# A three-layer interaction tower: one more tile per layer contracted in split form, two loads moved in the queue's order, and the low weights made later

## What was changed

Three things. Tile 12 of layers 1 and 2 is split, its low part made by VectorE, so that both tiles of the pair (12, 13) are split: 18 split tiles a block where there were 16. `x0a` and the first four tiles of `x0b` for block `b+2` (`heads`) are issued, in the second half of the body, ahead of that half's repeated rows, and in the first half ahead of the last pair's repeated rows, behind the write of the new block; before, both stood behind all repeated rows. The low weights are made behind layer 0's last product in the prologue, in the order stacked tiles, then split tiles from the last one down, and ScalarE waits only for those whose raw weights lie in `direct01`. With the other set of split tiles the weights are loaded in more pieces, by the function `steps`.

```diff
 SPLIT = {0: {},
-         1: {1: "pool", 3: "dve", 5: "pool", 7: "pool", 9: "pool", 11: "dve", 13: "pool", 15: "pool"},
-         2: {1: "pool", 3: "dve", 5: "pool", 7: "pool", 18: "dve", 9: "pool", 11: "pool", 13: "pool"}}
+         1: {1: "pool", 3: "dve", 5: "pool", 7: "pool", 9: "pool", 11: "dve", 12: "dve", 13: "pool", 15: "pool"},
+         2: {1: "pool", 3: "dve", 5: "pool", 7: "pool", 18: "dve", 9: "pool", 11: "pool", 12: "dve", 13: "pool"}}
...
-            def one_half(run, i, turned):
+            def one_half(run, i, turned, written):
                 b = run.b0 + i
-                for at, (n, g) in enumerate(zip(run.find(2, i), GROUPS[2])):
+                if written:
+                    sp.wait_ge(s_prod, run.products(run.find(0, i + 1)[-1]))
+                    heads(b + 2)
+                groups = list(zip(run.find(2, i), GROUPS[2]))
+                for at, (n, g) in enumerate(groups):
+                    if at + 1 == len(groups) and turned is not None:
+                        write_stage(turned, 1)
+                        sp.wait_ge(s_dram, turned * 128 + 32)
+                        heads(b + 2)
                     sp.wait_ge(s_prod, run.products(n))
                     for t in g:
                         load_x0rep(b + 1, t)
                     if turned is not None and at == STAGE_AT:
                         write_stage(turned, 0)
-                if turned is not None:
-                    write_stage(turned, 1)
-                    sp.wait_ge(s_dram, turned * 128 + 32)
             with nc.Fori(0, BT - 1, engines=[mybir.EngineType.SP], hint_back_edge=True) as bt:
                 run = Run(body, bt)
-                one_half(run, 0, bt + 1)
-                heads(bt * 2 + 2)
+                one_half(run, 0, bt + 1, False)
                 rest_of_x0b(bt * 2 + 2, run, 2)
-                one_half(run, 1, None)
-                heads(bt * 2 + 3)
+                one_half(run, 1, None, True)
                 rest_of_x0b(bt * 2 + 3, run, 3)
             run = Run(tail, BT - 1)
-            one_half(run, 0, None)
+            one_half(run, 0, None, False)
...
-            act.wait_ge(s_wlow, N_LOW)
+            act.wait_ge(s_wlow, max(len(cut_at) - N_CUT, 0))
...
             def low_weights():
                 dve.wait_ge(s_whigh, N_HIGH)
-                for l, t in tiles_of("split"):
+                for l, t in tiles_of("stack"):
+                    dve.tensor_tensor(w_stack_low[:, w_at[l, t], :], raw(l, t, MAPS),
+                                      w_stack[0:MAPS, w_at[l, t], :].bitcast(F32), ALU.subtract).then_inc(s_wlow, 1)
+                for l, t in sorted(tiles_of("split"), key=cut_at.get, reverse=True):
                     r = ROWS[l][t]
                     dve.tensor_tensor(w_low[0:r, w_at[l, t], :], raw(l, t, r),
                                       w_high[0:r, w_at[l, t], :].bitcast(F32), ALU.subtract).then_inc(s_wlow, 1)
-                for l, t in tiles_of("stack"):
-                    dve.tensor_tensor(w_stack_low[:, w_at[l, t], :], raw(l, t, MAPS),
-                                      w_stack[0:MAPS, w_at[l, t], :].bitcast(F32), ALU.subtract).then_inc(s_wlow, 1)
...
-                    if run.prologue and n == 2:
+                    if run.prologue and n == len(GROUPS[0]):
                         low_weights()
```

## The computation

```python
x0 = e            # (512, 39, 16), gathered from 39 tables
xk = e
for W, b in ((w0, b0), (w1, b1), (w2, b2)):
    z = relu(einsum('bhd,bkd,hks->bsd', x0, xk, W) + b[None, :, None])   # s = 128
    if not last:
        xk = z[:, :64, :]; direct.append(z[:, 64:, :])
    else:
        direct.append(z)
z = concatenate(direct, axis=1).sum(-1)
h = relu(concatenate([z, dense_ctx], 1) @ W_top1 + b_top1)
h = relu(h @ W_top2 + b_top2)
y = h @ W_top3
```

## Baseline

| | |
|---|---|
| median of 3 runs | 700.14 us (697.03 to 702.07) |
| the profiled execution's own time | 699.18 us |
| its span | 697.4 us |
| TensorE busy (matmul) | 664.3 us, 95% |
| VectorE busy | 566.4 us, 81% |
| GpSimd, ScalarE busy | 403.1 us, 242.9 us |
| moved by DMA | 121.02 MB, mean 174 GB/s |
| VectorE idle ahead of layer 0's products, for `x0b` | 32.0 us in all |

### One profiled run, no edit

The page is one execution under the profiler, slowest core; times in us unless marked ns, Lnnn a source line. Parts: engine busy times, 40 slices in busy tenths (PEclk is TensorE's granted clock), DMA queues, the critical chain, the costliest instruction groups (busy, mean ns, idle before and its releaser), DMA issues.

```text
span 697.4 us, 7619 instructions
## 1 busy us (share of the span) xinstructions
PE 664.3 (95%) x2047; PEld 372.7 (53%) x2047; DVE 566.4 (81%) x339; ACT 242.9 (35%) x314; POOL 403.1 (58%) x239
## 2 busy tenths in 40 slices
PE   6677999999999999999999999999999999999996
PEld 5533544655455555655455555555555546554554
DVE  7664949987899989987898889997899969984560
ACT  1223323441352425241453227240634145323421
POOL 6573986568589784578559974443444415450440
PEclk9777999999999999999999999999999999999998
DMA  7699965995399937986499739985599539940000
GB/s 205 168 243 230 233 211 123 236 253 162 107 233 234 239 91 182 236 209 175 124 230 233 195 86 218 243 205 177 138 239 242 170 82 234 239 114 0 0 1 2
DMA packets 51018, 121.02 MB, mean 174 GB/s; under 512 B 11391, under 2 KB 23001, under 8 KB 50886
## 3 DMA queue, kind: packets, MB, share of 16 engines
q1 hardware_dynamic: 43463, 115.88, 67.0%
q0 software_dynamic: 4320, 1.11, 1.7%
q10 hardware_dynamic: 3212, 3.77, 1.7%
HBM read 118.17 MB, written 4.91 MB: 177 GB/s over the span
## 4 chain that ended last, share of the span: by engine, by line
PE 69%; DVE 8%; DMA 8%; issue 5%; SPq 5%; POOL 2%; ACTq 1%; ACT 1%; DVEq 0%; POOLq 0%
PE banks L1115 65%; DVE prod L1015 5%; DMA x0b<-x_dram 4%; SPq L520 3%; DMA w_rows<-in_L_rec_w_dram 2%; POOL low L624 2%; DVE low L968 1%; DVE low L964 1%; PE banks L1221 1%; DMA x_dram<-turned 1%; ACTq L466 1%; POOL emb L611 1%; PE banks L1215 1%; PE banks L1214 1%; SPq L491 1%
## 5 line engine op out<-in xcount | busy, mean ns | idle before, releaser
L1115 PE MATMUL banks<-prod,w_whole 128*128 128x512 f32 (+1 forms) x928 | 429.3, 599 | 12.4 <-DVE prod L1015 12.4
L1015 DVE TENSOR_TENSOR prod<-x0rep,banks 128x2048 f32<-128x2048 f32 (+1 forms) x161 | 357.4, 2267 | 29.9 <-PE banks L1115 10.7
L624 POOL TENSOR_TENSOR low<-prod,high 128x1024 fp32r<-128x1024 f32 x96 | 239.5, 2497 | 216.6 <-ACT high L795 144.6
L1115 PEld LDWEIGHTS banks<-prod,w_whole 128*128 128x128 f32 (+1 forms) x928 | 176.2, 192 | 180.1 <-issue 157.7
L795 ACT ACTIVATE high<-prod 128x1024 fp32r<-128x1024 f32 x128 | 134.7, 1057 | 233.8 <-DVE prod L1015 196.9
L611 POOL DMA_INDIRECT emb<-in_tbl_dram,ids_sb x135 | 162.8, 1206 | 54.4 <-issue 38.5
L1115 PE MATMUL banks<-high,w_high 128*128 128x512 f32 x256 | 128.9, 584 | 0.0
L1015 DVE TENSOR_TENSOR prod<-x0b,x0a 117x2048 f32<-117x2048 f32 (+1 forms) x28 | 67.8, 2427 | 33.0 <-DMA x0b<-x_dram 32.0
L1115 PE MATMUL banks<-low,w_high 128*128 128x512 f32 x256 | 89.0, 429 | 3.2 <-POOL low L624 2.0
L1115 PE MATMUL banks<-high,w_low 128*128 128x512 f32 x256 | 80.6, 396 | 0.0
L1115 PEld LDWEIGHTS banks<-high,w_high 128*128 128x128 f32 x256 | 48.9, 191 | 58.7 <-issue 55.6
(11 more groups left out here) (79 smaller groups left out, 182.5 us busy)
## 6 DMA issues: line engine op xcount, KB each, us to landing
x0rep<-x_dram SPq DMA_DIRECT2D x312, 256.0 KB, 10.6
x0b<-x_dram SPq DMA_DIRECT2D x49, 468.0 KB
x0a<-x_dram SPq DMA_DIRECT2D x7, 468.0 KB
emb<-in_tbl_dram,ids_sb POOLq DMA_INDIRECT x135
x_dram<-turned SPq DMA_DIRECT2D x24, 78.0 KB
w_cols<-in_L_rec_w_dram ACTq DMA_DIRECT2D x1, 760.5 KB
w_rows<-in_L_rec_w_dram ACTq DMA_DIRECT2D x1, 760.5 KB
w_whole<-in_L_rec_w_dram SPq DMA_DIRECT2D x1, 576.0 KB
```

Source lines behind the costliest of these rows:

```text
L624: pool.tensor_tensor(low[:, g.low_slot[k], :], prod[:, g.slot + k, :], high[:, g.high_slot[k], :].bitcast(F32), ALU.subtract).then_inc(s_l ...
L1015: dve.tensor_tensor(dst, in0, in1, ALU.mult).then_inc(s_prod, 1)
L1115: mm = pe.matmul(z[l][:, cols], weights, data[:, cols], start=start, stop=stop)
```

## Timing with the edit

The edit cost 1.1% of the run time.

The changed kernel took 707.5 us (703.1 to 712.3) beside 701.1 us of the kernel before on the same chip: a ratio of 1.011, with a 95% interval of 1.006 to 1.016. It is slower by 1.1%, where 1% faster was forecast. Its profiled execution took 703.9 us, with a span of 702.1 us. Ratios in this document leave out executions in a slow state, medians don't.

A forecast was written before the change was run, and what follows sets the result against it. The prediction took TensorE to bound the kernel (busy 75.79 of 78 us in the loop body's first pass). Its terms, 5.2 + 0.5 + 1 = 6.7 us saved, gave 693.5 us, between 689 and 698.

The forecast's parts named there:

- 5.2 us of TensorE work saved by the split: Tile 12 split in layers 1 and 2: 15 tiles that count, each 0.35 us less TensorE, 5.2 us.
- 0.5 us by the later low weights: First layers: TensorE's 2.93 us wait for the product behind the low weights goes, but only 0.5 us reaches the end.
- 1 us by the earlier loads: x0a and x0b sooner: VectorE's waits for x0b go; TensorE has only 2.2 us idle in that pass; 1 us counted.
- VectorE has some 9 us to spare, and still fits: Loop body's first pass: VectorE busy 68.79 of 78 us, so one or two more low subtractions per half, 3.5 us, fit.
- the prediction's own counter-case: Three halves writing a new block: last pair's repeated rows 4 us late each, 12 us lost, 705.5 us; no separate chance given.

## Looking back

### Why the prediction was wrong

The forecast was 693.5 us, 1% faster, from 5.2 us of TensorE work saved by the split, 0.5 us by the later low weights and 1 us by the earlier loads. The kernel took 707.5 us, 1.1% slower than before.

**The main cause.** At the end of every half TensorE goes on with layer 0 only when VectorE has made the product of layer 1's last pair (16, 17). The change delays that product in two ways, and either is enough. The split puts the low part of tile 12 in front of it on VectorE. The new order of the first half puts the pair's repeated rows behind a write and five loads. With the 16 split tiles and the first half's loads of the kernel before, and the rest of the change kept, the kernel took 698.1 us, 0.999 of the time before; with the new order added 706.9 us; with the split added 709.0 us; with both, which is the changed kernel, 707.5 us. So putting back one of the two helps nothing, and they don't add up. In the first halves of the changed kernel the low part adds no delay, since VectorE makes it while the rows are still under way (VectorE, then TensorE, in the second of them):

```profile
317.35 1.22 DVE L968 TENSOR_TENSOR low<-prod,high 128x1024 fp32r<-128x1024 f32 x1
324.96 2.29 DVE L1019 TENSOR_TENSOR prod<-x0rep,banks 128x2048 f32<-128x2048 f32 x1 [6.40 <-DMA x0rep<-x_dram]
```

```profile
327.38 3.69 PE L1119 MATMUL banks<-prod,w_whole 117*128 117x512 f32 x8 [2.53 <-DVE prod L1019]
```

In the profiled execution, one of the two shorter of four, the loss is mostly the split's. The second halves and the tail took 304.4 us together beside 297.7 us before; of these 6.7 us more, 2.3 us are the tail's. The three first halves took 237.1 us beside 238.4 us before: the first got 4.3 us shorter, the second and third, where TensorE waited for the late rows, got 0.7 and 2.3 us longer. The new order without the split cost 8.8 us by the medians (706.9 beside 698.1 us), but 4.3 us of span in the two profiled executions, of which 3.5 us lie in one first half (81.31 us beside 77.81). The longer executions have no trace, so where the rest of their loss lies is not shown.

**The step that failed first: "VectorE has some 9 us to spare, and still fits".** The forecast counted two low parts more per half at their mean price, 3.5 us, against 9 us that VectorE idled in 78 us. The spare time was that of the whole half; the stretch that matters has none. In a second half of the changed kernel VectorE runs through without a gap, and TensorE waits behind it. VectorE, GpSimd and TensorE in order of time:

```profile
240.98 2.29 DVE L1019 TENSOR_TENSOR prod<-x0b,x0a 117x2048 f32<-117x2048 f32 x1
243.18 3.39 DVE L968 TENSOR_TENSOR low<-prod,high 128x1024 fp32r<-128x1024 f32 x1
246.49 2.27 DVE L1019 TENSOR_TENSOR prod<-x0rep,banks 128x2048 f32<-128x2048 f32 x1
```

```profile
241.22 4.26 POOL L627 TENSOR_TENSOR low<-prod,high 128x1024 fp32r<-128x1024 f32 x1 [3.73 <-PE banks L1119]
```

```profile
246.62 1.19 PE L1119 MATMUL banks<-low,w_high 128*128 128x512 f32 x4 [0.55 <-DVE low L968]
248.89 3.70 PE L1119 MATMUL banks<-prod,w_whole 117*128 117x512 f32 x8 [1.08 <-DVE prod L1019]
```

The row at 243.18 is tile 12's low part, between layer 0's first product and the last pair's. It took 3.39 us, not the mean of 1.75 us that was counted, because GpSimd subtracts at the same time; where no two such instructions overlapped, VectorE's took 1.22 us and GpSimd's 2.40 us. The Trainium skill's page "SBUF — State Buffer", section "Who interferes with whom", says that a VectorE instruction with two inputs in SBUF contends with a GpSimd instruction that reads SBUF; by that rule these two rows contend, and the trace agrees, with 3.39 us beside 1.22 and 4.26 beside 2.40. The rows read as if the two took turns: GpSimd's subtraction ended 2.2 us after VectorE's product of 240.98, and VectorE's low part 1.1 us after GpSimd's subtraction.

The middle one of the second halves shows what happens without the overlap. There GpSimd did not subtract at that moment, and the same low part at the same place in VectorE's order took 1.22 us:

```profile
395.73 1.22 DVE L968 TENSOR_TENSOR low<-prod,high 128x1024 fp32r<-128x1024 f32 x1
```

TensorE waited neither for it nor for the product behind it, and that half took 75.71 us, 0.28 us less than before. So it is the low part's place ahead of that product together with its stretched time that cost 1.5 and 3.2 us in the two other halves. With that low part moved to GpSimd those two fell from 76.85 and 78.15 us to 74.69 and 74.33 us, below the 75.34 and 74.97 us of before, though the middle one rose to 77.32 us and the whole kernel took 711.2 us. So the split's gain on TensorE was sized nearly right (0.32 us a tile in the last second half, beside 0.35 counted), but the delay on VectorE took more than that.

**The 1 us for x0a and x0b sooner.** VectorE's waits for `x0b` did shrink, from 32.0 to 11.2 us in all. But the prediction's own counter-case came true: in the three first halves the pair's repeated rows were late, VectorE waited 4.43, 6.40 and 5.99 us for them, and TensorE 0.45, 2.53 and 2.71 us, where it had waited 1.13, 1.13 and nothing. The prediction priced that case at 4 us a time, 705.5 us in all, and left it out of the sum, although both the write and the five loads were in the diff; without the split that order cost 8.8 us by the medians. That 705.5 us lies near the measured 707.5 us is in part luck: in the profiled execution the second and third first halves lost 3.0 us together, while the second halves and the tail, where that case still counted the split as a gain, lost 6.7 us.

**What the waits cost beyond themselves.** A wait of TensorE is followed by slow work in several places. With the low part on GpSimd, TensorE idled 3.83 us and the granted clock then stood at 0.50 for 5.4 us and more; in the changed kernel itself it stood at 0.50 behind a wait of 0.55 and one of 1.09 us at the end of the last second half (the stretch, then busy us of TensorE's matmuls and weight loads, VectorE, ScalarE and GpSimd, the granted clock, the share of DMA and GB/s):

```profile
558.80:562.00 3.20, 3.20 (x5) 1.31 (x4) 3.20 (x3) 0.00 (x0) 0.00 (x0) 0.50 0.00 1
```

```profile
558.25 5.39 PE L1119 MATMUL banks<-prod,w_whole 117*128 117x512 f32 x8 [1.09 <-DVE prod L1019]
```

These eight matmuls took 5.39 us, and 3.70 us at the end of the first second half, where the clock stayed up: that is the 1.7 us by which the last half lost more. Eight matmuls of layer 0 took 5.39 us also behind a wait of 2.95 us (16 splits, new order), and 3.69 us behind one of 1.13 us (16 splits, order of before): 1.7 us lost on top of the wait. Yet behind the waits of 2.53 and 2.71 us in the changed kernel they took 3.69 us. The trace of before has no such stretch between 70 us and the end of the layers. The prediction priced waits by their length only.

**The low weights, 0.5 us.** The forecast was that the wait of 2.93 us would go and that little of it would reach the end, because TensorE would wait longer just ahead of layer 0 of block 1. Without the delays named above (698.1 us) this came out: block 0's layer 1 ended 4.9 us sooner (its mark at 94.23 us beside 99.16), TensorE then waited 2.67 us for layer 0's product where it had waited 1.00 us, and the next half ended 1.7 us sooner (181.57 us beside 183.28). In the changed kernel the wait went too, and layer 1 began 5.5 us sooner on VectorE (56.58 us beside 62.07), but the mark came at 99.80 us: TensorE waited 5.31 us for a low part of GpSimd, which was between its gathers.

```profile
86.85 2.83 POOL L614 DMA_INDIRECT emb<-in_tbl_dram,ids_sb  x1 [0.16 <-issue]
89.69 3.56 POOL L627 TENSOR_TENSOR low<-prod,high 128x1024 fp32r<-128x1024 f32 x1
```

```profile
93.39 1.19 PE L1119 MATMUL banks<-low,w_high 128*128 128x512 f32 x2 [5.31 <-POOL low L627]
```

**What was not foreseen: a stop of ScalarE.** In the tail of the split kernels ScalarE stood still for 4.5 to 5.1 us between two copies, and TensorE waited 2.3 to 3.0 us for the `high` part behind them:

```profile
586.60 0.69 ACT L745 ACTIVATE direct<-banks,bias 64x512 f32<-64x512 f32 x1 [5.05 <-issue]
```

It stayed with the low part on GpSimd (tail 74.69 us), so it isn't VectorE's; without the split the tail was back at 71.38 us. The kernel before has such a stop too, but later, and TensorE didn't wait there:

```profile
600.58 2.00 ACT L795 ACTIVATE high<-prod 128x1024 fp32r<-128x1024 f32 x2 [7.65 <-issue]
```

In both, the profile has one packet of an instruction queue (q14) in the last 3 us of the stop: between 584 and 585 us in the changed kernel, between 598 and 599 us in the one before. Part of the 7.65 us may be a wait for the product. So the split seems to have moved the stop to a place where TensorE waits, rather than brought it. That the stop is a loading of code fits this, but the trace doesn't say for which engine the packet was. The Trainium skill's page "Runtime: NRT & Kernel Launch", section "Instruction fetch mechanics", says that a taken branch out of the loaded window forces a load of the target's code before the engine goes on; ScalarE has left its loop shortly before and the split lengthens its program, but no run here isolates that, and the cause stays open.

**What stays open.** How much of the loss is lower clock and how much wait was not taken apart for the timed executions, which spread over 9 us in the changed kernel and over 17 us with the new order alone; and the low part of tile 12 was not tried at another place in VectorE's order.

### What to carry to other kernels

Ask of work that is to move to an engine with spare time not what share of the stage is spare, but what stands behind it in that engine's program and who waits for that; here one low part of 3.4 us ahead of one product cost more than 0.32 us a tile gave. Price the work as it runs beside the other engines, not by its mean: the same low part took 1.22 us in the half that lost nothing. A load asked for earlier on one queue makes another later: write down which one, and when its reader wants it. When a part of a change is undone and nothing is gained, undo the other parts with it too, since two delays of the same product hide each other.

### What the runs showed of the hardware

A subtraction with both inputs in SBUF took 1.22 us on VectorE alone and 3.39 us beside one of GpSimd, which itself went from 2.40 to 4.26 us; VectorE's products with one input in PSUM stayed at 2.27 to 2.29 us in the rows shown here. The granted clock fell to 0.50 behind waits as short as 0.55 and 1.09 us close together in one place (558.25 us), and did not fall behind 0.55 and 1.08 us in another (248.89 us), nor behind single waits of 2.53 and 2.71 us. ScalarE stood still for up to 5.14 us with nothing in the profile to wait for, while a packet of an instruction queue was moved.
